# The opening of a four-layer graph network: loads from two queues, constant rows spread by TensorE, and a new order of steps

## What was changed

The first pair's transposed x and one table are loaded from ScalarE's queue. The table joins what were two loads (the identity and the columns of constants). The five rows come in the small `spread` load and are spread over the partitions by three products with ones (`sr0`, `sr1`, `sr2`), each followed by a copy on ScalarE; the two broadcast loads go. The tile of ones is filled by VectorE and has 128 partitions. A new step `warm` makes eight 128x128 products of ones with ones; the list of TensorE has it as `warm:0` behind `pv2:0`, and no other place calls it. The lists of all engines and the table of banks are new throughout.

```diff
-ROW_PARTS = ((FC_B0, GAMMA), (GAMMA, len(ROWS)))
+ROW_PARTS = ((FC_B0, BETA), (BETA, B_FC3), (B_FC3, len(ROWS)))
+WARM = 8
...
 TENSOR_ORDER = """
-sp0:0 cst:0 p0:0 kb0:0 p0:1 pt0:0 kb0:1 cst1:0 pv0:0 comb:0 pt0:1 xt1:0 p0:2 tt1:0 xc1:0 s1:0 pv0:1 sp3:0 pt1:0
...
+cst:0 sp0:0 sr1:0 sr0:0 p0:0 kb0:0 p0:1 cst1:0 kb0:1 pt0:0 sp3:0 pv0:0 comb:0 xt1:0 pt0:1 p0:2 pv0:1 tt1:0 xt1:1
+xc1:0 kb0:2 s1:0 tt1:1 p0:3 xc1:1 pt0:2 pt1:0 s1:1 pv1:0 pv0:2 p0:4 pt1:1 xt1:2 sr2:0 kb0:3 pv1:1 xc1:2 xt2:0 tt1:2
...
+cb2:1 pt2_3:0 pt2_1:0 pt2_0:0 sc:1 xt2:2 pt1:3 pv2:0 warm:0 ot2:0 v2:2 pv1:3 pt2_3:1 xt3:0 kt2:2 pt2_0:1 p3:0 kb0:4
...
 SCALAR_ORDER = """
-p0c:0 exp0:0 pt0c:0 w0hi:0 log:0 p0c:1 hi0:2 chi:0 exp0:1 mhi:0 hi1:0 pt0c:1 tt1c:0 xc1c:0 whi2:0 exp1:0 whi1:0
...
+sr0c:0 sr1c:0 w0hi:0 log:0 p0c:0 exp0:0 p0c:1 pt0c:0 log:1 hi0:2 chi:0 exp0:1 mhi:0 hi1:0 pt0c:1 p0c:2 whi2:0 hi0:3
...
             load_weight(wide["0"][:, :, 0:D], "fc_w0_t", s["weight0_loaded"])
             sp.dma_start(spread[:], ins["spread"]).then_inc(s["spread_loaded"], 16)
-            load_xt(0)
-            sp.dma_start(columns[:], ins["columns"]).then_inc(s["columns_loaded"], 16)
-            sp.dma_start(ident[:], ins["ident"]).then_inc(s["ident_loaded"], 16)
             load_adj(0)
             load_xt(1)
             load_x(0)
-            load_rows(0)
...
-            load_rows(1)
...
+            def warm_up(pair):
+
+                pe.wait_ge(s["ones_done"], 1)
+                for _ in range(WARM):
+                    last = pe.matmul(bank_of("warm", pair)[:, 0:P], ones[:], ones[:], start=True, stop=True)
+                last.then_inc(drained["warm"], 1)
+
+            def spread_added_rows(part):
+                def emit(pair):
+                    pe.wait_ge(s["spread_loaded"], 16)
+                    pe.wait_ge(s["ones_done"], 1)
+                    take_bank(pe, f"sr{part}", pair)
+                    first, end = ((len(SPREAD) + i) * D for i in ROW_PARTS[part])
+                    pe.matmul(bank_of(f"sr{part}", pair)[:, 0:end - first], ones[0:1, :], spread[:, first:end],
+                              start=True, stop=True).then_inc(made[f"sr{part}"], 1)
+                return emit
...
+            def copy_rows(part):
+                def emit(pair):
+                    first, end = ROW_PARTS[part]
+                    ready(act, made[f"sr{part}"], pair)
+                    act.activation(flat(rows[:, first:end]), bank_of(f"sr{part}", pair)[:, 0:(end - first) * D], ACT.Copy)\
+                       .then_inc(drained[f"sr{part}"], 1)
+                return emit
...
+            act.dma_start(flat4(at(xt0, 0)), ins["x_turned"][0]).then_inc(xt_loaded[0], 16)
+            act.dma_start(table[:], ins["table"]).then_inc(s["table_loaded"], 16)
             act.preload_act_table_set("natural_log_exp_and_others")
             for name, pair in steps(SCALAR_ORDER):
                 step[name](pair)
```

More of the change, by code:

```diff
@@ new lines @@
+xc1:0 kb0:2 s1:0 tt1:1 p0:3 xc1:1 pt0:2 pt1:0 s1:1 pv1:0 pv0:2 p0:4 pt1:1 xt1:2 sr2:0 kb0:3 pv1:1 xc1:2 xt2:0 tt1:2
+v2:0 kt2:0 pt0:3 cb2:0 qt2:0 pv0:3 xt2:1 s1:2 xt1:3 sc:0 qt2:1 p0:5 pt1:2 v2:1 tt1:3 pv1:2 xc1:3 pt2_2:0 kt2:1 s1:3
+cb2:1 pt2_3:0 pt2_1:0 pt2_0:0 sc:1 xt2:2 pt1:3 pv2:0 warm:0 ot2:0 v2:2 pv1:3 pt2_3:1 xt3:0 kt2:2 pt2_0:1 p3:0 kb0:4
+pt2_1:1 kb3:0 pt2_2:1 xt2:3 qt2:2 cb2:2 pv2:1 sc:2 pt3:0 v2:3 pt0:4 ot2:1 qt2:3 pv0:4 xt3:1 pv3:0 kt2:3 cb2:3
+pt2_1:2 pt2_3:2 pt2_2:2 sc:3 p3:1 pt2_0:2 kb3:1 kb0:5 xt1:4 pt2_2:3 pv2:2 p0:6 tt1:4 ot2:2 pt0:5 xc1:4 xt3:2 s1:4
@@ new lines @@
+pv0:5 pt2_1:3 pt2_3:3 pt2_0:3 p3:2 pt1:4 xt1:5 kb3:2 kb0:6 pv2:3 pv1:4 pt3:1 ot2:3 tt1:5 pv3:1 p0:7 xc1:5 pt0:6 s1:5
+pt3:2 pv0:6 xt3:3 pv3:2 xt2:4 xt1:6 p3:3 kb0:7 pt1:5 kb3:3 tt1:6 pv1:5 xc1:6 s1:6 kt2:4 v2:4 qt2:4 cb2:4 pt0:7 pt3:3
+pt1:6 sc:4 xt2:5 pv1:6 pv0:7 v2:5 xt1:7 kt2:5 cb2:5 pt2_3:4 tt1:7 pt2_2:4 pt2_1:4 xc1:7 qt2:5 s1:7 pt2_0:4 xt2:6
+sc:5 pv2:4 qt2:6 pt1:7 ot2:4 kt2:6 pv1:7 xt3:4 v2:6 pv3:3 pt2_3:5 p3:4 pt2_2:5 cb2:6 xt2:7 pt2_1:5 sc:6 pt2_0:5
+pv2:5 v2:7 pt2_0:6 kb3:4 pt2_3:6 cb2:7 ot2:5 pt2_2:6 kt2:7 pt2_1:6 qt2:7 xt3:5 pv2:6 sc:7 pt3:4 ot2:6 pv3:4 p3:5
@@ L98 @@
-pt3c:6 exp3:7 p3c:7 pt3c:7
+sr0c:0 sr1c:0 w0hi:0 log:0 p0c:0 exp0:0 p0c:1 pt0c:0 log:1 hi0:2 chi:0 exp0:1 mhi:0 hi1:0 pt0c:1 p0c:2 whi2:0 hi0:3
+hi1:1 tt1c:0 hi0:4 whi3:0 whi1:0 exp0:2 tt1c:1 xc1c:0 exp1:0 pt1c:0 pt0c:2 xc1c:1 whi0:0 p0c:3 exp1:1 pt1c:1 hi1:2
+sr2c:0 p0c:4 hi2:0 tt1c:2 xc1c:2 exp0:3 v2c:0 kt2c:0 pt0c:3 hi0:5 qt2c:0 hi2:1 log:2 hi1:3 exp1:2 exp2_3:0 qt2c:1
+pt1c:2 p0c:5 exp2_0:0 exp2_2:0 v2c:1 tt1c:3 exp2_1:0 xc1c:3 pt2_2c:0 kt2c:1 pt2_3c:0 pt2_1c:0 exp1:3 pt2_0c:0 hi0:6
+pt1c:3 hi2:2 ot2c:0 exp2_3:1 exp2_0:1 exp2_2:1 pt2_3c:1 hi3:0 v2c:2 exp2_1:1 log:3 pt2_0c:1 p3c:0 pt2_1c:1 kt2c:2
@@ new lines @@
+pt2_2c:1 exp3:0 qt2c:2 hi2:3 ot2c:1 exp0:4 pt3c:0 log:4 exp2_1:2 pt0c:4 v2c:3 exp2_3:2 qt2c:3 hi3:1 exp2_2:2 kt2c:3
+pt2_1c:2 pt2_3c:2 pt2_2c:2 exp2_0:2 exp2_2:3 pt2_0c:2 p3c:1 hi1:4 exp2_3:3 ot2c:2 exp0:5 p0c:6 tt1c:4 exp2_1:3
+pt0c:5 hi3:2 exp2_0:3 xc1c:4 exp1:4 pt2_3c:3 pt2_0c:3 pt2_1c:3 pt2_2c:3 hi1:5 pt1c:4 exp3:1 ot2c:3 hi0:7 exp3:2
+pt3c:1 tt1c:5 log:5 p3c:2 exp0:6 pt0c:6 xc1c:5 p0c:7 pt3c:2 hi3:3 exp1:5 hi1:6 pt1c:5 p3c:3 hi2:4 tt1c:6 exp0:7
+exp3:3 xc1c:6 kt2c:4 exp1:6 v2c:4 qt2c:4 pt0c:7 pt3c:3 pt1c:6 log:6 hi2:5 exp2_3:4 exp2_1:4 hi1:7 v2c:5 exp2_2:4
@@ L99 @@
+kt2c:5 pt2_3c:4 exp2_0:4 pt2_2c:4 tt1c:7 xc1c:7 pt2_1c:4 qt2c:5 pt2_0c:4 hi2:6 exp1:7 log:7 ot2c:4 exp2_0:5 pt1c:7
+exp2_3:5 exp2_1:5 hi3:4 exp2_2:5 qt2c:6 pt2_3c:5 v2c:6 kt2c:6 p3c:4 pt2_2c:5 pt2_1c:5 hi2:7 pt2_0c:5 exp2_0:6 ot2c:5
+exp2_3:6 exp2_2:6 v2c:7 exp2_1:6 pt2_0c:6 pt2_3c:6 pt2_1c:6 pt2_2c:6 kt2c:7 qt2c:7 hi3:5 exp3:4 ot2c:6 pt3c:4
+exp2_1:7 exp2_0:7 exp2_2:7 hi3:6 exp2_3:7 pt2_1c:7 pt2_0c:7 pt2_3c:7 pt2_2c:7 exp3:5 ot2c:7 p3c:5 pt3c:5 hi3:7
+exp3:6 p3c:6 pt3c:6 exp3:7 p3c:7 pt3c:7
 """
@@ L112 @@
[L112 to L116, removed]
+ones:0 consts:0 cols0:0 qk0:0 z0:0 max0:0 qk0:1 w0lo:0 cols1:0 z0:1 max0:1 rinv0:0 x1:0 clo:0 mlo:0 lo1:0 rinv0:1
@@ new lines @@
+qk0:2 x1:1 consts2:0 cols3:0 lo1:1 z0:2 row1:0 max0:2 z1:0 qk0:3 max1:0 rinv1:0 rinv0:2 row1:1 z1:1 max1:1 sum1:0
+x1:2 stats1:0 mean1:0 gam1:0 lo1:2 qk0:4 x2:0 row1:2 z0:3 rinv1:1 lo2:0 max0:3 sum1:1 stats1:1 mean1:1 ac2:0 gam1:1
+x2:1 rinv0:3 bias2:0 x1:3 lo2:1 z1:2 max1:2 sc3:0 sc0:0 lo1:3 qk0:5 sc1:0 rinv1:2 sc2:0 ac2:1 sum1:2 stats1:2
+mean1:2 gam1:2 row1:3 z1:3 max1:3 bias2:1 x2:2 sc3:1 sc1:1 lo2:2 rinv1:3 sc0:1 rinv2:0 sc2:1 o2:0 x3:0 ac2:2 sum1:3
+stats1:3 lo3:0 mean1:3 gam1:3 qk3:0 x2:3 z3:0 max3:0 z0:4 max0:4 bias2:2 lo2:3 sc1:2 rinv0:4 sc2:2 rinv2:1 ac2:3
@@ new lines @@
+sc3:2 o2:1 x3:1 x1:4 sc0:2 lo3:1 rinv3:0 y:0 bias2:3 sc2:3 sc0:3 qk3:1 sc1:3 z3:1 sc3:3 rinv2:2 z0:5 lo1:4 max0:5
+qk0:6 o2:2 x3:2 max3:1 row1:4 z1:4 max1:4 lo3:2 rinv0:5 x1:5 qk3:2 rinv1:4 z3:2 rinv2:3 lo1:5 max3:2 sum1:4 rinv3:1
+o2:3 z0:6 stats1:4 mean1:4 max0:6 y:1 gam1:4 x3:3 row1:5 x2:4 qk0:7 rinv0:6 z1:5 max1:5 x1:6 rinv3:2 lo3:3 rinv1:5
+y:2 lo1:6 qk3:3 z3:3 z0:7 lo2:4 max0:7 sum1:5 stats1:5 row1:6 max3:3 z1:6 rinv0:7 max1:6 mean1:5 gam1:5 ac2:4
+rinv1:6 bias2:4 x2:5 sc3:4 lo2:5 sc1:4 x1:7 sc2:4 ac2:5 sum1:6 lo1:7 stats1:6 bias2:5 sc0:4 mean1:6 row1:7 gam1:6
@@ L117 @@
+rinv3:3 x2:6 z1:7 rinv2:4 max1:7 lo2:6 sc0:5 sc3:5 rinv1:7 sc1:5 o2:4 x3:4 sc2:5 sum1:7 stats1:7 lo3:4 mean1:7
+gam1:7 ac2:6 y:3 x2:7 qk3:4 bias2:6 sc0:6 sc2:6 sc3:6 lo2:7 sc1:6 rinv2:5 ac2:7 z3:4 bias2:7 o2:5 x3:5 rinv2:6
+max3:4 lo3:5 sc1:7 rinv3:4 sc0:7 sc2:7 o2:6 y:4 x3:6 sc3:7 qk3:5 lo3:6 z3:5 max3:5 rinv2:7 qk3:6 o2:7 x3:7 rinv3:5
+z3:6 lo3:7 max3:6 y:5 qk3:7 z3:7 rinv3:6 max3:7 y:6 rinv3:7 y:7
 """
 GPSIMD_ORDER = """
-fills:0 neg0:0 neg0:1 xb0:0 neg1:0 lo0:2 scale2q:0 xb0:1 full1:0 neg1:1 wlo2:0 neg0:2 wlo1:0 full1:1 lo0:3 rstd1:0
@@ L124 @@
+rstd1:2 xb2:2 xb3:0 rstd1:3 neg0:4 neg1:5 lo0:6 xb0:6 neg0:5 xb3:1 full1:4 neg1:6 xb2:3 full1:5 neg0:6 lo0:7 rstd1:4
+xb2:4 xb3:2 neg0:7 full1:6 xb3:3 rstd1:5 xb2:5 xb0:7 full1:7 neg1:7 rstd1:6 xb2:6 rstd1:7 xb3:4 xb3:5 xb2:7 xb3:6
 xb3:7
@@ L127 @@
 BANKS = {
[L128 to L132, removed]
[30 rows of a table removed]
+    "warm": (2,),
+    "sp0": (1,),
+    "sp3": (0,),
+    "sr0": (4,),
+    "sr1": (7,),
+    "sr2": (7,),
+    "cst": (4,),
+    "cst1": (1,),
+    "comb": (2,),
[30 rows of a table added]
 }
 SEMAPHORES = (
-    "columns_loaded ident_loaded weight0_loaded spread_loaded rows0_loaded rows1_loaded wq1_loaded wk1_loaded context_loaded "
+    "table_loaded weight0_loaded spread_loaded wq1_loaded wk1_loaded context_loaded "
     "weight2q_loaded weight2k_loaded weight2v_loaded weight3_loaded "
@@ L221, in build_program @@
         ps = ctx.enter_context(nc.psum_tensor("ps", [P, 8, 512], F32))
-        ident = sb("ident", [P, P])
-        ones = sb("ones", [1, P])
-        spread = sb("spread", [1, len(SPREAD) * D])
+        table = sb("table", [P, P + C * len(COLUMNS) + len(SCALARS)])
+        ident = table[:, 0:P]
+        column = table[:, P:P + C * len(COLUMNS)].rearrange("p (c n) -> p c n", c=C)
```

(48 more changed lines are left out.)

55 lines of the change are left out of this document (9 added, 46 removed), and 62 rows, old and new, of tables (BANKS, PRODUCTS).

## The computation

```python
# L0: attention from two numbers for each node
fp = x @ fc_w.T + fc_b
logits = (fp @ q_w.T + q_b) + swap(fp @ k_w.T + k_b)
x = softmax(leaky(logits + (1 - adj) * -1e9)) @ fp + x
# L1: one dense head, context weights, layer norm
s = where(adj == 0, -1e18, ((x @ Wq + bq) @ (x @ Wk + bk).T) / 16)
x = layernorm(x + (softmax(s) @ x) @ Wc) * gamma + beta
# L2: eight heads of 32, bias from a gate and log(adj)
s = Q @ K.T / sqrt(32) + (x @ w_g[:256])[:, None] + (x @ w_g[256:])[None, :] + b_g + log(adj + 1e-9)
x = softmax(s) @ (x @ W_v + b_v) + x
# L3: as L0, with other weights
fp = x @ W_fc + b_fc
x = softmax(leaky(...)) @ fp + x
```

## Where the time went without the edit

| | |
|---|---|
| time, median of 3 runs | 216.89 us (216.48 to 219.2) |
| time of the profiled execution | 216.86 us |
| its span, slowest core | 215.0 us |
| spans of the 8 cores | 211.9 to 215.0 us |
| TensorE (PE) busy | 193.0 us (90%) |
| ScalarE (ACT) busy | 157.2 us (73%) |
| VectorE (DVE) busy | 152.6 us (71%) |
| GpSimd (POOL) busy | 74.7 us (35%) |
| DMA, mean over the span | 49 GB/s |

### Profiler output for the unedited kernel

The page is one execution under the profiler, slowest core; times in us unless marked ns, Lnnn a source line. Parts: engine busy times, 40 slices in busy tenths (PEclk is TensorE's granted clock), DMA queues, the critical chain, the costliest instruction groups (busy, mean ns, idle before and its releaser), DMA issues. The chain is left out here.

```text
span 215.0 us, 5646 instructions; the slowest of 8 cores (211.9 to 215.0 us)
## 1 busy us (share of the span) xinstructions
PE 193.0 (90%) x1744; PEld 171.2 (80%) x1744; DVE 152.6 (71%) x621; ACT 157.2 (73%) x550; POOL 74.7 (35%) x74
## 2 busy tenths in 40 slices
PE   2999998979989999899999999998999879797863
PEld 0788895969879899599987989997999768685741
DVE  0324539976898786989749996998579975665661
ACT  2015448647789999987899975777869999999360
POOL 0004557896625043205418510855113200220031
PEclk9999699999999999999999999999999999999995
DMA  3798800511060000052000301000010000010012
GB/s 112 183 243 273 165 19 2 124 52 49 3 122 2 3 2 5 2 108 66 2 3 2 101 0 43 11 3 0 0 52 2 5 0 3 2 49 4 0 49 98
DMA packets 10462, 10.52 MB, mean 49 GB/s; under 512 B 833, under 2 KB 9281, under 8 KB 10434
## 3 DMA queue, kind: packets, MB, share of 16 engines
q1 hardware_dynamic: 10434, 10.18, 18.4%
HBM read 8.08 MB, written 2.10 MB: 47 GB/s over the span
## 5 line engine op out<-in xcount | busy, mean ns | idle before, releaser
L737 ACT ACTIVATE te_sb<-te_sb,nmax 128x128 f32<-128x128 f32 x128 | 49.7, 396 | 1.9 <-DVE nmax L1025 1.9
L1025 DVE CUSTOM_DVE_ANT_0 te_sb<-ps,pair_bias_sb 128x128 f32<-128x128 f32 x128 | 28.7, 285 | 4.3 <-PE ps L555 4.0
L737 ACT ACTIVATION_READ_ACCUMULATOR te_sb<-te_sb,nmax 128x1 f32 x128 | 24.9, 195 | 0.0
L684 ACT ACTIVATE e_sb<-leaky_sb,nmax 128x128 f32<-128x128 f32 x48 | 18.9, 400 | 6.9 <-DVE nmax L914 4.6
L675 ACT ACTIVATE fp_sb<-ps 128x512 f32<-128x512 f32 x16 | 9.5, 591 | 17.0 <-DVE qk_sb L869 17.0
L859 DVE TENSOR_TENSOR xlo<-ps,xhi 128x512 fp32r<-128x512 f32 x24 | 16.4, 685 | 7.2 <-ACT xhi L667 7.2
L531 PE MATMUL ps<-fp_sb,pt_sb 128*128 128x256 f32 x64 | 18.7, 418 | 1.4 <-ACT pt_sb L694 0.9
L1157 POOL TENSOR_TENSOR xb_sb<-x,rows 128x512 f32<-128x512 f32 x8 | 10.4, 1304 | 26.8 <-DVE y L957 20.5
L566 PE MATMUL ps<-ident,te_sb 128*128 128x128 f32 x128 | 18.1, 275 | 1.4 <-ACT ptm_sb L717 0.9
L717 ACT ACTIVATE ptm_sb<-ps 128x512 f32<-128x512 f32 x32 | 17.9, 597 | 1.0 <-PE ps L566 0.7
L1152 POOL TENSOR_TENSOR x2b<-x,rows 128x512 f32<-128x512 f32 x8 | 10.4, 1303 | 21.4 <-DVE x L1065 19.7
(11 more groups left out here) (131 smaller groups left out, 574.5 us busy)
## 6 DMA issues: line engine op xcount, KB each, us to landing
xt<-in_x_turned SPq DMA_DIRECT2D x8, 256.0 KB, 4.8
x<-in_x SPq DMA_DIRECT2D x8, 256.0 KB, 5.4
out<-y SPq DMA_DIRECT2D x8, 256.0 KB, 2.5
adj<-in_adj SPq DMA_DIRECT2D x8, 128.0 KB, 3.6
rows<-in_rows SPq DMA_DIRECT2D x1, 512.0 KB, 10.1
w_2v<-in_W_v_and_gate SPq DMA_DIRECT2D x1, 258.0 KB, 9.6
w<-in_fc_w_t SPq DMA_DIRECT2D x1, 256.0 KB, 3.4
te_sb<-in_Wq_t SPq DMA_DIRECT2D x1, 256.0 KB, 7.5
```

The costliest lines, as they stand in the source:

```text
L684: last = act.activation(at(e[n], pair)[:, g, :], at(lk[n], pair)[:, g, :], ACT.Exp, bias=at(nmax[n], pair)[:, g:g + 1], accum_out=at(rsum[ ...
L737: last = act.activation(at(te2, pair)[:, j, c, g, :], at(te2, pair)[:, j, c, g, :], ACT.Exp, scale=-1.0, bias=at(nmax2, pair)[:, j, c, g:g ...
L1025: last = dve.tensor_tensor_reduce(at(te2, pair)[:, j, c, g, :], bank_of(f"sc{j}", pair)[:, (c * G + g) * P:(c * G + g + 1) * P], at(pair_b ...
```

## Expected

TensorE was taken to bound the kernel: 216.9 + 3 (`sr0`, `sr1`) + 0.6 (`sr2`) + 2.2 (`warm`) - 4 (earlier clock rise) = 218.7, less 0.7 for the lists: 218.0 us, 8 times in 10 between 212.5 and 223.0.

## On the chip

Change in run time: +2.8%.

The changed kernel takes 224.09 us in the median of 4 runs (222.92 to 224.16), the kernel before 217.94 us in the runs beside it. The ratio is 1.028 with a 95% interval of 1.022 to 1.034: slower by 2.8%, about 6 us.

A forecast was written before the change was run, and what follows sets the result against it.

The forecast's parts named there:

- TensorE bounds the kernel and the opening counts: Middle and opening: TensorE is busy 130.5 of the middle 140 us; added work there counts nearly in full, opening savings too.
- I expect the clock to rise before or within the first projection: Opening: unbroken wide products behind `cst` end half speed early, halving the first and second pairs' projections; saves 3.5 to 4.5 us.
- `sr0` and `sr1` cost 2.2 to 4 us: Ahead of the first projection: two added 512-column row products, each 2.07 us early or 1.12 us later; 2.2 to 4 us.
- The start is level: Opening: the table arrives about 1 us earlier than the columns did, but `cst` has nothing to run ahead of it; no change.
- `warm` costs 2.2 us: Middle of TensorE's order: pure load, 16 instructions at 0.12 to 0.19 us each, about 2.2 us; can't raise the opening's clock.
- The new lists, -0.7 us: Middle: new lists may close or open a few us of TensorE's 9.5 us of waits; put at -0.7 us on balance.

## Review

### Why the prediction was wrong

**Main cause.** The changed opening is slower because it puts more work on TensorE in a part of the program that runs at half speed (weight loads of 333 ns instead of 190), and because that work, products that spread a row with one row of ones (one row deep), did not raise TensorE's speed. There are five such products (`sp0`, `sr1`, `sr0`, `sp3` and later `sr2`); four of them lie in the opening, and `sr1` and `sr0` are new there. With the same five products over 128 rows, zeros behind the first, in the same order, the kernel took 214.0 us instead of 224.1: the first projection took 1.9 us (2.0 on one core) instead of 3.4 to 3.8, and no core fell back to half speed in the opening, where seven of eight had done so in the changed kernel.

How the loss adds up is seen at the first transposes of `x1`. In the mean over the cores they started at 24.8 us before and at 32.6 us in the changed kernel. With the new lists alone behind the old opening they started at 27.6 us, and those 2.8 us came back: to the last transposes of `x3` it was 172 us instead of 176, and that kernel took 217.8 us, level with the kernel before. With the new queues, table and order but the rows written by DMA they started at 29.6 us: about 2 us more, mostly as `sp0` now waits behind the table. The last 3 us or so came with the row products `sr0` to `sr2`. These figures are from one profiled execution of each kernel. (The one with the rows by DMA took 219.8 us in the median, 4.3 us less than the changed one, but its four executions spread over 217.4 to 220.9 us, so the trace is the better measure.) Another 2.0 us of the loss, a third of it, lie behind the last transposes of `x3`, 14.6 us in the mean instead of 12.7. No row product runs there, and the cause is open.

**That TensorE bounds the kernel and the opening counts.** Right. With the new lists, the time from the first transposes of `x1` to the last of `x3` was 172 us on nearly every core, whether the opening was short or long, so a later opening moved the end by as much.

**"I expect the clock to rise before or within the first projection", 3.5 to 4.5 us back.** This step failed, and it decides the miss. On the slowest core TensorE worked without a pause from 7.35 to 20.7 us, and the projection still took 3.78 us; the weight loads became fast in the second pair's projection, near 24 us, about 9 us behind the start of the first projection, as on the slowest core before the change (near 18 us). On two of the eight cores the rise came at the very end of the first projection (3.42 and 3.45 us), and on one not before about 35 us. I took all wide products for alike. The row products are wide (512 columns) but one row deep. With 128 rows the rise came where I had forecast it. That one-row products also let the speed fall is less sure. With the eight products of ones moved to the front, one core had the full speed ahead of the row products (`sp0` in 1.12 us) and lost it in them (3.38 us, then 3.78 us for the projection), but another lost it already within `cst`, whose products have two columns, ahead of any row product. How long TensorE had been busy doesn't decide it either, if busy means what the page of the profile counts: in the changed kernel it was busy in 8.05 of 8.05 us ahead of the first projection, and that projection still ran at half speed.

**The second slow stretch.** The prediction had no term for it. TensorE fell back to half speed once more, for 3.4 us on every core before (21.6 to 25.0 us on the slowest) and for 6.8 us on six cores after, with `sp3` newly placed in it, which took 2.0 us there instead of 1.1. The new lists behind the old opening had the same 6.8 us on seven cores and cost nothing on balance, so its length belongs to what the lists gave and took. With deep products it was gone. Why the kernel before had it too, though no row product stood near it there, is open.

**`sr0` and `sr1` cost 2.2 to 4 us.** The size was right for their own time (3.5 us). What they do to the work behind them was left out: moved behind the second pair's projection they ran at full speed on seven of eight cores (2.0 us), but the slow stretch behind them grew from 6.8 to 10.2 us, and the kernel still took 223.3 us.

**"The start is level."** Missed. The table's arrival was forecast 1 us earlier than that of the constants before; in the mean over the cores it was 0.5 us earlier (6.1 instead of 6.5 us), and on the slowest core 1.2 us later. What the step left out is `sp0`: before, it ran while the constants were on their way, and now it runs behind `cst` and takes 1.9 us. With the 3.5 us of the row products and the 0.5 us won back this makes the first projection start 5.0 us later in the mean (14.1 instead of 9.1 us; 15.4 instead of 8.7 on the slowest core).

**`warm` costs 2.2 us.** Missed in size. Its 16 instructions held TensorE for 1.9 us, 0.12 us each, beside weight loads of 186 to 192 ns, so the lower of the two values in the prediction was the right one. Of the 1.9 us about 0.7 us were a wait for ScalarE's copy anyway, and the rest was made up for later: without it the kernel took 223.3 us, and the time from the first `x1` to the last `x3` transposes was the same. That it stood in the middle and could not help the opening was right: it ran from 83.2 to 85.1 us. At the front it left the time at 223.0 us.

**The new lists, -0.7 us.** About right: with them behind the old opening the ratio to the kernel before is 1.000 (0.996 to 1.004).

### What to carry to other kernels

Ask of each product in an opening not only how long it takes but how deep it is. Here a broadcast by a product with one row of ones was cheap at full speed (1.12 us for 512 columns), and in the opening the first projection behind such products took 3.4 to 3.8 us while they were one row deep, and 1.9 to 2.0 us when they were 128 rows deep. Padding them to 128 rows with zeros cost a 2.0 us fill on VectorE and made the kernel 10 us faster, 7 us of which lie in the opening. Where the granted clock reads 1.00 from the start, check it with the time of one weight load (here 333 ns under a reading of 1.00, against 190 ns). Compare the same fixed step (here the first transposes of `x1`) over all cores: the slowest core alone made the table look late, and the mean showed that it wasn't.

### What the runs showed of the hardware

- One-row products of 512 columns didn't raise TensorE's speed: behind 8.05 us of them and of `cst` the first projection of the changed kernel still took 3.78 us. When the same products were 128 rows deep it had risen within them on seven cores and just behind them on the eighth (the first projection took 1.89 us on seven and 2.02 us on one, and its weight loads on the slowest core 188 to 192 ns instead of mostly 333 to 338).
- Eight 128-row products of ones at the head brought the full speed to `cst` on three cores (1.50 to 1.69 us) and not on the other five (2.69 to 2.72 us). What parts the cores is open: TensorE had idled for 2.54 us ahead of `cst` on one of the three (core 1), and not at all on one of the five (core 7).
- TensorE fell back to half speed while it was busy without a pause: at 28.1 us in the changed kernel (2.00 of 2.00 us busy on both sides), at 21.6 us in the kernel before (3.00 of 3.00 us busy ahead of it, 1.00 of 1.00 us around it). What sets that off is open: two-column products ran ahead of it in both, and with the deep row products it didn't come.
- The recorded granted clock was 1.00 for the first 28 us of the changed kernel's slowest core while weight loads took 333 ns and more until about 24 us, and matched the instruction times from its first change on (weight loads of 337 ns under 0.50, `sp3` in 1.97 us instead of 1.12). On core 5 it was 1.00 throughout the opening, with half speed until about 35 us.
- An identical program reached the same step between 26.4 and 34.1 us on different cores, in part through the time at which one 76.5 KB load landed (4.84 to 7.26 us on two of them), in part through whether the speed had risen (the second pair's projection took 1.89 us on one of the two and 3.62 on the other). Why it had on some cores and not on others is open.
- In the last 15.4 us of the changed kernel the granted clock read 0.67 to 0.81 from 208 to 217 us and 0.50 behind that, while TensorE still worked (6.50 of 9.00 us, then 0.83 of 3.00), and they were 3.1 us longer than in the kernel with deep products. Before the change it read 1.00 up to 209 of 215 us. Why it fell earlier was not tested.
